# Layers behind the attention sweeps rewritten as pipelines over trios of groups, with their inputs fetched earlier and their tables 128 partitions tall

**Profile.** The page is one execution under the profiler, slowest core; times in us unless marked ns, Lnnn a source line. Parts: engine busy times, 40 slices in busy tenths (PEclk is TensorE's granted clock), DMA queues, the critical chain, the costliest instruction groups (busy, mean ns, idle before and its releaser), DMA issues. The chain is left out here.

```text
span 5173.3 us, 64774 instructions
## 1 busy us (share of the span) xinstructions
PE 2629.4 (51%) x20860; PEld 2418.8 (47%) x20861; DVE 2304.3 (45%) x3069; ACT 557.6 (11%) x1074; POOL 3537.5 (68%) x3522
## 2 busy tenths in 40 slices
PE   3855144654735456454546433566633333366664
PEld 3742044544735446444545431466632333266663
DVE  6999268632875248742686224111141111411113
ACT  1827000210002100110002100000000000100001
POOL 6777777777777777777777750477736777177772
PEclk9959566866569666785668756555555555555556
DMA  1000043113521144112531122211111111111111
GB/s 36 3 2 2 2 107 96 52 53 64 137 57 54 53 89 121 47 54 52 115 94 52 53 48 69 76 53 53 53 23 58 53 53 53 18 53 53 53 53 27
DMA packets 159366, 290.23 MB, mean 56 GB/s; under 512 B 64458, under 2 KB 90024, under 8 KB 158914
## 3 DMA queue, kind: packets, MB, share of 16 engines
q0 software_dynamic: 109824, 199.76, 18.5%
q1 hardware_dynamic: 49340, 87.69, 4.8%
HBM read 261.73 MB, written 25.06 MB: 55 GB/s over the span
## 5 line engine op out<-in xcount | busy, mean ns | idle before, releaser
L1350 POOL DMA_INDIRECT held<-table,tsrc x1760 | 1752.4, 996 | 536.2 <-issue 534.7
L1405 PE MATMUL ps<-rows_of,member 128*125 128x128 f32 x2544 | 855.2, 468 | 670.3 <-DMA rows_of<-table,sdst 330.5
L1405 PEld LDWEIGHTS ps<-rows_of,member 128*125 128x125 f32 x2544 | 639.6, 328 | 695.8 <-issue 695.8
L1405 PE MATMUL ps<-held,member 128*125 128x128 f32 x3520 | 595.1, 337 | 645.6 <-DVE held L1383 484.3
L1405 PEld LDWEIGHTS ps<-held,member 128*125 128x125 f32 x3520 | 545.0, 243 | 667.1 <-issue 667.1
L1350 POOL DMA_INDIRECT rows_of<-table_rel,skind x416 | 392.4, 943 | 348.0 <-ACTq L1445 221.6
L1719 PE MATMUL ps<-scores_src,y 125*128 125x100 bf16 x5376 | 453.5, 253 | 278.4 <-DVE y L1664 278.4
L1350 POOL DMA_INDIRECT rows_of<-table,tsrc x440 | 415.1, 943 | 249.1 <-issue 133.8
L1719 PEld LDWEIGHTS ps<-scores_src,y 125*128 125x128 bf16 x5376 | 407.9, 121 | 293.0 <-issue 293.0
L1350 POOL DMA_INDIRECT rows_of<-table,sdst x416 | 392.5, 943 | 216.5 <-issue 126.5
L1383 DVE TENSOR_TENSOR held<-held,ps 128x1024 f32<-128x1024 f32 (+2 forms) x228 | 268.8, 1179 | 607.7 <-DMA held<-table,tsrc 607.7
(11 more groups left out here) (394 smaller groups left out, 3260.3 us busy)
## 6 DMA issues: line engine op xcount, KB each, us to landing
h<-place_list SPq DMA_DIRECT2D x112, 500.0 KB
held<-table,tsrc POOLq DMA_INDIRECT x1760, 2.5
table_rel<-stage SPq DMA_DIRECT2D x50, 250.0 KB
rows_of<-table,tsrc POOLq DMA_INDIRECT x440, 2.5
rows_of<-table_rel,skind POOLq DMA_INDIRECT x416, 2.5
rows_of<-table,sdst POOLq DMA_INDIRECT x416, 2.5
by_source<-pair,row_of POOLq DMA_INDIRECT x325
table<-h SPq DMA_DIRECT2D x24, 187.5 KB
```

What stands on the lines that cost most here:

```text
L1350: nc.gpsimd.indirect_dma_start(rows[n % slots][:, b * D:(b + 1) * D], None, table, bass.IndirectOffsetOnAxis(ap=index[:, i + b:i + b + 1], ...
L1405: last = nc.tensor.matmul(k.ps[0:L, bass.ds(to_acc[b], D)], one, rows[n % slots][:, b * D:(b + 1) * D], start=False, stop=False, skip_grou ...
```

**Timings so far.**

- Time, median of 3: 5176.24 us (5169.56 to 5177.22)
- Profiled execution: 5174.97 us, span 5173.3 us
- Busy: PE / PEld / DVE / ACT / POOL: 51% / 47% / 45% / 11% / 68%
- Granted TensorE clock, mean: 0.644
- HBM: 261.73 MB read, 25.06 MB written, 55 GB/s over the span
- Gathers in the attention layers: 1760, mean 996 ns busy
- Gathers in the three later sweeps: 416, 416 and 440, mean 943 ns busy

**Task.**

```python
for i in range(4):                  # four attention layers, 4 heads of 32, self loops added
    h = x_ @ W[i]                   # weights: softmax over a node's incoming edges of
    x_ = segment_sum(h[src] * softmax(leaky_relu(a_src.h[src] + a_dst.h[dst])), dst) + b[i]   # relu between
x = layernorm(x + x_)
agg = segment_mean(h_rel[edge_type, dst], src)       # h_rel[r] = x @ (sum_b alpha[r, b] * base[b]), 8 relations
x = layernorm(x + layernorm(agg) * gamma + beta + bias + x @ W_self)
o = relu(x @ Wl + bl + segment_mean(x[dst], src) @ Wr + br)
x = layernorm(x + o / (norm(o) + 1e-6))
x = layernorm(x + concat(x, segment_mean(x[src], dst)) @ W.T + b)
```

**Change tried.** The chain of blocks behind the attention layers becomes four blocks, in which all engines work on trios of groups (nine, the last of one group): `relations_layer`, `neighbours_layer`, `self_and_neighbours_layer`, `result_of_layers`. The layer norm's squares and their sums, the square roots and the Relu of the third layer are ScalarE's. The products of `x` with `w_l` and with half of `w_cat` move ahead of the sweep whose block they are in, behind the table's stores. Seventeen loads are issued during the fourth attention sweep into memory that is free there, and the lists by source, the relation weights and one addition are done by VectorE between blocks of that sweep. The tables in HBM and the tiles stored to them get 128 partitions in place of 125 (the last three hold zeros), and the place lists of the attention layers are broadcast to 128. The output is stored by trios in two parts, of 112 and 13 partitions.

```diff
-def products(k, x, jobs):
-    nc = k.nc
...
-def store_table(k, pairs):
-    nc = k.nc
-    with nc.Block() as block:
-        @block.sync
-        def _(sp):
-            for to, what in pairs:
-                sp.dma_start(to, what).then_inc(k.stored.sem, 16)
-            sp.wait_ge(k.stored.sem, k.stored.at(16 * len(pairs)))
-    k.stored.base += 16 * len(pairs)
...
-        table = k.table.rearrange("(l g) f -> l g f", l=L)
+        table = k.table.rearrange("(l g) f -> l g f", l=P)
...
-                0).broadcast_to([L, BODY * P])).then_inc(k.places_in[u].sem, 16)
+                0).broadcast_to([P, BODY * P])).then_inc(k.places_in[u].sem, 16)
+    if i == 3:
+        prefetch_sync(k, sp)
...
-    sweep_vector(k, dve, k.held, k.tloc, GAT, True)
+    if i == 3:
+        dve.sem_inc(k.freed.sem, 1)
+        sweep_vector(k, dve, k.held, k.tloc, GAT, True, lambda n: beside_fourth_sweep(k, dve, n))
+    else:
+        sweep_vector(k, dve, k.held, k.tloc, GAT, True)
...
+def prefetch_sync(k, sp):
+    p = k.inputs
+    sp.wait_ge(k.freed.sem, k.freed.at(1))
+    sp.wait_ge(k.scattered.sem, k.scattered.at(16 * CE))
+    loads = [(k.sorted_pair, k.by_source.rearrange("(p c) v -> p c v", p=P)),
+             (k.w_base, p["L1_gnn_weight"].rearrange("b i o -> i b o")),
+             (k.alpha, p["L1_gnn_alpha"].rearrange("r b -> (r b)").unsqueeze(0).broadcast_to([P, REL * BASES])),
+             (k.y[0:L, :, :], p["x"].rearrange("(g l) f -> l g f", l=L)),
+             (k.w_self, p["L1_gnn_weight_self_loop"]), (k.w_l, p["L2_gnn_Wl"]), (k.w_r, p["L2_gnn_Wr"]),
+             (k.w_cat, p["L3_gnn_W"]), (k.tself_last, k.tself_list)]
+    loads += [(to, p[name].unsqueeze(0).broadcast_to([P, D])) for to, name in (
+        (k.gamma, "L1_gnn_ln_gamma"), (k.beta, "L1_gnn_ln_beta"), (k.bias1, "L1_gnn_bias"), (k.bias_l, "L2_gnn_bl"),
+        (k.bias_r, "L2_gnn_br"), (k.bias3, "L3_gnn_b"))]
+    loads += [(k.sgroup_last[32 * n:32 * n + 1, :], k.sgroup_list[n:n + 1, :]) for n in (TO_ACC, TO_COUNT)]
+    for to, what in loads:
+        sp.dma_start(to, what).then_inc(k.loaded.sem, 16)
...
+def beside_fourth_sweep(k, dve, n):
+    if n == 20:
+        lists_by_source(k, dve)
+    if 24 <= n < 32:
+        relation_weights(k, dve, [n - 24])
+    if n == 36:
+        y = k.y[0:L, :, :]
+        k.dve_step(dve, k.nc.vector.tensor_tensor(y, y, row(k.bias[0:L, :], G), ALU.add))
...
+def centre(k, dve, x, q):
+    nc, g = k.nc, trio(q)
+    k.dve_step(dve, nc.vector.tensor_reduce(k.total_of[:, g], x[:, g, :], AX.X, ALU.add))
+    nc.vector.scalar_tensor_tensor(x[:, g, :], col(k.total_of[:, g], D), -1.0 / D, x[:, g, :], ALU.mult,
+                                   ALU.add).then_inc(k.centred.sem, 1)
+def spread(k, act, x, q, scale, bias):
+    nc, g = k.nc, trio(q)
+    for n in range(g.start, g.stop):
+        last = nc.scalar.activation(k.squares[:, n % TRIO, :], x[:, n, :], ACT.Square, accum_out=k.square_of[:, n:n + 1])
+    k.act_step(act, last)
+    nc.scalar.activation(k.square_of[:, g], k.square_of[:, g], ACT.Sqrt, bias=bias,
+                         scale=scale).then_inc(k.rooted.sem, 1)
...
+def multiply_trio(k, pe, xt, weight, bank, q):
+    for n in range(trio_size(q)):
+        last = k.nc.tensor.matmul(result_in(k, bank, q)[:, D * n:D * (n + 1)], xt[:, L * n:L * (n + 1)], weight,
+                                  start=True, stop=True)
+    last.then_inc(k.multiplied.sem, 1)
+def lift_trio(k, act, xt, bank, q):
+    k.nc.scalar.copy(xt[:, 0:L * trio_size(q)], turned_in(k, bank, q)).then_inc(k.lifted.sem, 1)
+def store_trio(k, sp, q):
+    table = k.table.rearrange("(l g) f -> l g f", l=P)
+    sp.dma_start(table[:, trio(q), :], k.x[:, trio(q), :]).then_inc(k.stored.sem, 16)
...
+def relations_layer(k):
...
+            k.pool_step(pool, nc.gpsimd.memset(k.eps[:, :], 1e-5))
+            for n in range(STAGES):
+                k.pool_step(pool, nc.gpsimd.memset(k.stage[n][96:P, :], 0.0))
+            nc.gpsimd.memset(k.x[96:P, :, :], 0.0).then_inc(k.pool_done.sem, 1)
+            for n in range(STAGES):
+                pool.wait_ge(k.tabled[n].sem, k.tabled[n].at(16 * len(range(n, G, STAGES))))
+            sweep_gpsimd(k, pool, k.rows, k.table_rel, k.skind, blocks)
...
+            table = k.table_rel.rearrange("(l g r) f -> l g (r f)", l=P, r=REL)
+            for g in range(G):
+                sp.wait_ge(k.first_half.sem, k.first_half.at(g + 1))
+                sp.wait_ge(k.second_half.sem, k.second_half.at(g + 1))
+                sp.dma_start(table[:, g, :], k.stage[g % STAGES][:, :]).then_inc(k.tabled[g % STAGES].sem, 16)
...
+            def evict(q):
+                for n in range(trio_size(q)):
+                    g = TRIO * q + n
+                    dve.wait_ge(k.multiplied.sem, k.multiplied.at(g + q + 1))
+                    if g >= STAGES:
+                        dve.wait_ge(k.tabled[g % STAGES].sem, k.tabled[g % STAGES].at(16 * (g // STAGES)))
+                    nc.vector.tensor_copy(k.stage[g % STAGES][0:L, 4 * D:], halves(g)[1]).then_inc(
+                        k.second_half.sem, 1)
+                dve.wait_ge(k.multiplied.sem, k.multiplied.at(trio(q).stop + q + 1))
+                nc.vector.tensor_copy(w[:, trio(q), :], result_in(k, 6, q).rearrange("p (g f) -> p g f", f=D)).then_inc(
+                    k.taken.sem, 1)
+            total(k, lambda ins: ch(dve, ins))
+            for q in range(TRIOS):
+                g = trio(q)
+                last = nc.vector.tensor_tensor(
+                    z[:, g, :].rearrange("p g (e c) -> p (g e) c", c=C),
+                    k.ps[0:L, g.start * D:g.stop * D].rearrange("p (a c) -> p a c", c=C),
+                    col(k.r100[:, g.start * HEADS:g.stop * HEADS], C), ALU.mult)
+            ch(dve, last)
+            dve.sem_inc(k.emptied.sem, 1)
+            dve.wait_ge(k.pool_done.sem, k.pool_done.at(1))
+            for q in range(TRIOS + 2):
+                if q < TRIOS:
+                    ch(dve, nc.vector.tensor_tensor(y[:, trio(q), :], y[:, trio(q), :], z[:, trio(q), :], ALU.add))
+                    centre(k, dve, y, q)
+                if 1 <= q <= TRIOS:
+                    norm(q - 1)
+                if q >= 2:
+                    evict(q - 2)
...
+            act.wait_ge(k.pool_done.sem, k.pool_done.at(1))
+            for q in range(TRIOS + 2):
+                if q < TRIOS:
+                    act.wait_ge(k.centred.sem, k.centred.at(q + 1))
+                    spread(k, act, y, q, 1.0 / D, k.eps[0:L, :])
+                if 1 <= q <= TRIOS:
+                    lift(q - 1)
+                if q >= 2:
+                    evict(q - 2)
...
+            def multiply(q):
+                xt = k.xt[q % 2]
+                pe.wait_ge(k.lifted.sem, k.lifted.at(q + 1))
+                for n in range(trio_size(q)):
+                    g = TRIO * q + n
+                    if g >= 2:
+                        pe.wait_ge(k.first_half.sem, k.first_half.at(g - 1))
+                        pe.wait_ge(k.second_half.sem, k.second_half.at(g - 1))
+                    for m in range(2):
+                        last = nc.tensor.matmul(halves(g)[m], xt[:, L * n:L * (n + 1)],
+                                                k.w_rel[:, 512 * m:512 * (m + 1)], start=True, stop=True)
+                    last.then_inc(k.multiplied.sem, 1)
+                if q:
+                    pe.wait_ge(k.taken.sem, k.taken.at(q))
+                multiply_trio(k, pe, xt, k.w_self, 6, q)
+            pe.wait_ge(k.emptied.sem, k.emptied.at(1))
+            turn(0)
+            for q in range(TRIOS):
+                if q + 1 < TRIOS:
+                    turn(q + 1)
+                multiply(q)
...
+def neighbours_layer(k):
...
+            def join(q):
+                g = trio(q)
+                dve.wait_ge(k.rooted.sem, k.rooted.at(2 * q if q else 1))
+                ch(dve, nc.vector.reciprocal(k.square_of[:, g], k.square_of[:, g]))
+                ch(dve, nc.vector.tensor_tensor(z[:, g, :], z[:, g, :], col(k.square_of[:, g], D), ALU.mult))
+                ch(dve, nc.vector.tensor_tensor(z[:, g, :], z[:, g, :], row(k.gamma[0:L, :], trio_size(q)), ALU.mult))
+                ch(dve, nc.vector.tensor_tensor(z[:, g, :], z[:, g, :], w[:, g, :], ALU.add))
+                centre(k, dve, z, q)
...
+            ch(dve, nc.vector.tensor_scalar(k.degree[:, :], k.ps[0:L, ACC:ACC + G], 1.0, None, ALU.max))
+            ch(dve, nc.vector.reciprocal(k.degree[:, :], k.degree[:, :]))
+            for q in range(TRIOS + 2):
+                if q < TRIOS:
+                    ch(dve, nc.vector.tensor_tensor(z[:, trio(q), :], sums_of(k, q), col(k.degree[:, trio(q)], D),
+                                                    ALU.mult))
+                    if q == TRIOS - 1:
+                        dve.sem_inc(k.emptied.sem, 1)
+                    centre(k, dve, z, q)
+                if 1 <= q <= TRIOS:
+                    join(q - 1)
+                if q >= 2:
```

(202 more changed lines are left out.)

462 lines of the change are left out of this document (271 added, 191 removed).

**Predicted.** Behind the sort GpSimd's indirect transfers were taken to set the pace, the change acting on its gaps. Savings of 94, 21, 46 and 46 us sum to 207, giving 4969 us, range 4925 to 5015.

**Effect.** Faster: a run takes 4.3% less time than it did.

The changed kernel takes 4949.41 us (median of 4, 4948.48 to 4951.37) against 5176.05 us in the same session: ratio 0.9565, interval 0.9549 to 0.9582. It is 227 us faster; 207 had been forecast.

What follows compares the result with a forecast made beforehand.

Steps and rivals of the forecast that it cites:

- The gaps in GpSimd's gathers: GpSimd stands still 221.6, 90.1 and 115.4 us between the later sweeps, some 84 us follow the last; the change acts there.
- the tail: Stretch behind the last sweep to the kernel's end: 38 us forecast for 84, 46 saved.
- The first gap: GpSimd's wait between the fourth sweep and the fifth: 128 of 221.6 us were to remain, 94 saved.
- the relation stage: Relation products and table before the fifth sweep: TensorE 2.7 us a group, 67 for 25, 95 with bubbles.
- the size of the bubbles: Idle time per trio in the relation products, taken as 3 us.
- the third gap: Wait before the last sweep: ScalarE takes squares and Relu, x product moves behind the gathers; 69 us for 115, 46 saved.
- the second gap: Wait between fifth and sixth sweeps: nine trios at 5 us of VectorE and one store, 69 us for 90, 21 saved.
- 125 partitions use few DMA engines: Stores at 108 GB/s, share 0.29: 125 partitions reach about five of sixteen engines; 128 expected two to three times as fast.
- 128 partitions might transfer no faster: Milder miss, for the wider transfers: no gain in speed from 128 partitions, 5030 us; no chance given.
- No gain in the attention layers: Attention layers gain nothing: GpSimd sets their time, its idle time there all issue, 534.7 of 536.2 us.
- the strongest way to slower: 17 loads and extra VectorE steps hold back the fourth sweep's gathers, short dependent steps cost more: 5230 us; slower 0.02.

**Why the prediction was right, and where it was off.**

It said 4969 us in a range of 4925 to 5015; 4949.4 was measured, a gain of 227 us for 207 forecast.

**The main cause is the rewrite as pipelines over trios, above all the overlap of engines that it brings.** GpSimd's gathers pace this kernel, and between sweeps they waited while VectorE, ScalarE, TensorE and the stores took turns. With the pipelines alone, all transfers at 125 partitions and the loads behind the fourth sweep, the kernel took 5018.1 us against 5177.5: 159 of the 227 us. That run shows the worth of the rewrite as a whole. It also took work out of the gaps: in the last three, VectorE's work fell from 167 us to 106, with squares, sums and Relu given to ScalarE and whole additions moved beside a sweep. By an estimate from the three engines' busy time per microsecond in these gaps (281 us in 300 before, 234 in 162 with the pipelines alone), some 50 us of the 138 saved there are less work and some 88 are overlap; no run isolates them. The earlier loads are worth 44 (4993.3 us with them put back behind the sweep), the wide stores 24.5 (4973.9 with the later stores put back to 125). The sum of the three, 228, is the measured gain, but only counted in this order: the serial kernel with wide stores took 5086.4 us, and on top of these the pipelines bring 93. So the pipelines bring 159 and then the wide stores 24.5, or the wide stores 88 and then the pipelines 93.

**What bounds the kernel: right.** The gaps in GpSimd's gathers were named as what the change acts on. Measured from one sweep's last gather to the next one's first, they shrank from 222.5, 91.0 and 116.3 us to 119.3, 61.6 and 57.0, and the tail from 95.3 to 42.4: 245 us. The first gap owes only a third to the pipelines: 33 of its 103 us came with them alone, 49 with the earlier loads (GpSimd's wait behind the fourth sweep is 60.6 us with the loads behind it and 11.8 with them beside it) and 22 with the wide relation stores.

**The gaps' sizes: right in order, each somewhat too cautious.** Forecast savings were 94, 21, 46 and 46 us; measured 103, 29, 59 and 53. In the relation stage the 67 us of TensorE's work for 25 groups were right: it was busy 65.5 of the 85 us from 3103 to 3188. The step that missed there is the size of the bubbles, 3 us a trio in the forecast and some 2.2 measured. In the third gap 69 us were expected to remain and 56.1 did, as ScalarE's squares and Relu hid largely behind VectorE: 36 us of VectorE and 29 of ScalarE in the same 47. In the second gap 5 us of VectorE per trio was right (44.6 us for nine), with less around it than supposed; that VectorE's work would hardly shrink was wrong, as it fell from 59.1 us to 45.2.

**That 125 partitions use few DMA engines: right.** Before, stores ran at 108 GB/s and a share of 0.29; the kernel before with wide stores alone ran them at 230 GB/s and 0.60, and took 5086.4 us against 5174.4. The page "DMA: Bandwidth & Descriptors" of the Trainium skill, section "Why a DMA increments its semaphore by 16 and not by 1", says that a transfer spreads over the largest number of engines up to 16 that divides the slowest dimension of both its sides, which makes 5 engines of 125 partitions and 16 of 128. By that rule, the trace agrees: 5 of 16 is 0.31, and the narrow stores' share was 0.29 before and 0.31 in the changed kernel with its later stores put back to 125.

**What wide transfers are worth: wrong in size.** That 128 partitions might transfer no faster was priced at 60 us, as if narrow stores were exposed. They cost 24.5, nearly all in the relation table of 12.8 MB, where GpSimd waits 118.1 us in place of 95.6. In the other gaps the pipeline hides a narrow store as well as a wide one. In the serial kernel, where less is hidden, the same widening is worth 88 us.

**No gain in the attention layers: right, and it is the trap of this change.** VectorE waited 16.8 us for its first place list in the second layer, and 70.6 for such lists over the four. Wide transfers cut these waits from 69.7 us to 20.0 over the four layers, but with them put back to 125 partitions the kernel took 4944.5 us, not more than the 4949.4 of the changed one. GpSimd's own idle time there, 536.2 us, was all issue but for 2 us before and 1 us after.

**What wasn't foreseen: 19.6 us lost in and ahead of the sweeps.** The forecast counted the work moved beside the gathers as free. It did name the loads and the extra VectorE steps in the fourth sweep as the strongest way to slower, held that unlikely, and put no term for it into the sum. The steps do cost, in three of the sweeps: a VectorE addition of two operands in SBUF, 3.49 us long, holds up one GpSimd gather for 3 us. There are four, and with them left out the kernel took 4936.9 us, 12.5 less. That is this step's miss: the sweep is paced by GpSimd, so what VectorE does beside it isn't free merely because VectorE has 8 us to spare in every 10. Some 5 us more are lost before the first gather. Of them 2.93 us are GpSimd clearing the rows of h that pad the table; the rest, and the last 2 of the 19.6, weren't isolated.

**What to carry to other kernels.**

Look for the engine that sets the pace and count only its idle time: 50 us less of another engine's waiting was worth nothing here, while 245 us out of the pacing engine's gaps came through but for 20 us, of which four moved additions took 12.5 back. Two remedies for the same gap don't add: wide stores gave 88 us alone and 24.5 behind a pipeline, so price a change against the kernel that it will stand in. When work is moved beside a GpSimd-paced sweep, prefer pieces that are short or take one operand from PSUM, and look at the gathers beside them.

**What the runs showed of the hardware beyond that.**

- GpSimd's issue of a gather stood at 3.84 to 4.14 us in place of 0.94 all four times that VectorE ran an addition of 125 x 3200 with both inputs in SBUF (3.49 us), and at 0.94 with the additions left out. Each addition delayed one gather, not the following ones. The one-hot comparisons (1.20 us), with one input in PSUM, ran beside gathers of 0.94. The page "SBUF — State Buffer" of the Trainium skill, section "SBUF: two separate sides", calls the ports that VectorE and GpSimd share an exclusive lock, taken for the whole instruction by whichever starts first, also by a VectorE operation with two SBUF inputs where the GpSimd operation reads SBUF. By that rule, the trace agrees, as a gather reads its offsets from a tile in SBUF: the gather that starts at 3292.78, inside the addition of 3292.33, ends 0.8 us behind it.
- The same shows beside shorter VectorE instructions in the attention layers, before the change and after: there a gather takes 996 and 998 ns in the mean, where the later sweeps before had 943. In the first attention sweep of the kernel after, 64 of 440 gathers took over 1 us, up to 2.68, and each of them overlapped a VectorE instruction; the 128 with none beside took at most 0.95. By an estimate from the mean and the median, 1760 gathers at 54 ns above 944 are 95 us of GpSimd's time, which this change left as they were. No run takes these instructions away, so that they are the cause isn't shown.
- In the serial kernel TensorE ran the relation products at a granted clock of 0.78 with narrow stores (busy 48 of 84 us) and of 1.00, the upper of its two levels, with wide ones (busy 43 of 45): there faster stores gave back clock as well as waiting. In the changed kernel, with the same wide stores, it was 0.83, busy 62 of 80 us.
